# DLRM tower on one core: tables loaded in two pieces, pick banks alternating by set, and idle products on TensorE

**Trace summary.** The page is one execution under the profiler, slowest core; times in us unless marked ns, Lnnn a source line. Parts: engine busy times, 40 slices in busy tenths (PEclk is TensorE's granted clock), DMA queues, the critical chain, the costliest instruction groups (busy, mean ns, idle before and its releaser), DMA issues.

```text
span 445.8 us, 7240 instructions
## 1 busy us (share of the span) xinstructions
PE 373.7 (84%) x2848; PEld 346.6 (78%) x2848; DVE 169.7 (38%) x346; ACT 169.9 (38%) x392; POOL 297.9 (67%) x295
## 2 busy tenths in 40 slices
PE   0237689999999999999999999989999999999137
PEld 0236688988898988988898889877989889888036
DVE  3326453541536143712364335315261428201011
ACT  1122436421662256234642274216532462246101
POOL 5747787777777777777777777777777877730000
PEclk9976689999999999999999999999999999999759
DMA  8847531448435662554145924444256415210310
GB/s 167 184 153 206 167 112 54 131 109 81 122 91 140 84 121 60 158 98 133 49 150 99 129 56 133 106 86 118 80 149 93 116 49 164 70 30 1 104 28 2
DMA packets 37199, 46.61 MB, mean 105 GB/s; under 512 B 19359, under 2 KB 29223, under 8 KB 37166
## 3 DMA queue, kind: packets, MB, share of 16 engines
q1 hardware_dynamic: 26590, 26.73, 27.6%
q0 software_dynamic: 9216, 18.89, 15.5%
q10 hardware_dynamic: 1360, 0.53, 0.5%
HBM read 37.27 MB, written 8.86 MB: 103 GB/s over the span
## 4 chain that ended last, share of the span: by engine, by line
PE 66%; DMA 15%; SPq 9%; ACT 4%; issue 4%; DVE 2%
PE dot_ps L328 26%; PE pick_ps L309 16%; DMA dots<-in_tbl 10%; PE tail_ps L352 8%; PE tail_ps L360 6%; PE feat_ps L297 5%; DMA scratch<-dots 4%; SPq L215 4%; PE tail_ps L349 4%; SPq L201 2%; ACT feats L516 2%; PE tail_ps L365 2%; DMA h<-scratch 1%; SPq L203 1%; DVE pairs_lo L438 1%
## 5 line engine op out<-in xcount | busy, mean ns | idle before, releaser
L284 POOL DMA_INDIRECT rows<-in_tbl,idx x288 | 297.1, 1032 | 96.0 <-issue 83.5
L309 PE MATMUL pick_ps<-onehot,parts 125*128 125x256 f32 x1024 | 141.3, 300 | 41.1 <-DVE parts L443 29.8
L309 PEld LDWEIGHTS pick_ps<-onehot,parts 125*128 125x128 f32 x1024 | 134.9, 206 | 45.4 <-issue 19.6
L421 DVE TENSOR_SCALAR onehot<-ids_bc,row_of 125x512 fp32r<-125x512 int32 x256 | 113.0, 496 | 60.3 <-PE pick_ps L309 53.4
L328 PE MATMUL dot_ps<-feats 128*118 128x108 f32 x1024 | 120.8, 269 | 8.6 <-issue 8.0
L328 PEld LDWEIGHTS dot_ps<-feats 128*118 128x118 f32 x1024 | 112.0, 182 | 17.6 <-issue 13.5
L527 ACT COPY dots<-dot_ps 54x216 f32<-54x216 f32 x256 | 85.2, 333 | 46.8 <-PE dot_ps L328 40.5
L516 ACT COPY feats<-pick_ps 128x512 f32<-128x512 f32 x32 | 25.8, 808 | 78.8 <-PE pick_ps L309 78.8
L411 DVE COPY feats<-feat_ps 128x512 f32<-128x512 f32 (+1 forms) x40 | 25.5, 638 | 62.1 <-PE feat_ps L297 62.1
L297 PE MATMUL feat_ps<-ident,rows 128*128 128x128 f32 x288 | 42.1, 273 | 0.7 <-DVE feats L411 0.7
L430 DVE TENSOR_SCALAR h<-tail_ps,bias 128x256 f32<-128x256 f32 x24 | 11.6, 484 | 67.6 <-PE tail_ps L352 44.7
(11 more groups left out here) (26 smaller groups left out, 110.3 us busy)
## 6 DMA issues: line engine op xcount, KB each, us to landing
ids_bc<-in_ids_t SPq DMA_DIRECT2D x32, 256.0 KB, 9.2
scratch<-dots SPq DMA_DIRECT2D x32, 182.2 KB
rows<-in_tbl,idx POOLq DMA_INDIRECT x288, 4.2
dots<-in_tbl SPq DMA_DIRECT2D x6, 500.0 KB
scratch<-dots SPq DMA_DIRECT2D x32, 87.8 KB
h<-scratch SPq DMA_DIRECT2D x96, 27.0 KB
dense_t<-in_dense SPq DMA_DIRECT2D x8, 128.0 KB, 7.7
rows<-in_tbl SPq DMA_DIRECT2D x2, 500.0 KB
```

The source lines that it names most:

```text
L284: pool.indirect_dma_start(out=rows[:, i, slot, :], out_offset=None, in_=tables[f][:, :], in_offset=bass.IndirectOffsetOnAxis(ap=idx[:, t, ...
L309: mm = pe.matmul(pick_ps[:, t, 0:COLS], parts[:, 2 * k + t, part, c, :], onehot[:, n % RING, t * COLS:(t + 1) * COLS], start=(c == 0 and p ...
L421: nc.vector.tensor_scalar(onehot[:, n % RING, :], ids_bc[0:PICK_K, k, :], row_of[0:PICK_K, c:c + 1], None, ALU.is_equal).then_inc(onehot_r ...
```

**Starting point.**

- median of 3 runs: 448.57 us (447.6 to 448.67)
- profiled execution: 447.58 us, span 445.8 us
- TensorE busy in matmuls: 373.7 us (84%)
- GpSimd busy: 297.9 us (67%)
- VectorE, ScalarE busy: 169.7 us, 169.9 us (38% each)
- chain that ended last: PE 66%, DMA 15%, SyncE's queue 9%, ACT 4%
- mean granted clock of TensorE: 0.954
- one duo of the steady stretch (150 to 197.44 us): 47.44 us, TensorE busy 45.28 us, 36 gathers
- TensorE's waits for cut tables, 0 to 100 us: 29.8 us
- granted clock, 425 to 435 us: 0.50

**Reference program.**

```python
# ids: 2048 x 26; tables: 26 of 1000 to 125000 rows x 128; dense: 2048 x 128
combined = concatenate([dense[:, None, :]] + [tbl_f[ids[:, f]] for f in range(26)], axis=1)   # 2048 x 27 x 128
interactions = einsum('bfd,bgd->bfg', combined, combined)
z = concatenate([dense, interactions[:, iu0, iu1]], axis=1)     # 351 pairs above the diagonal
h = concatenate([z, dense], axis=1)                             # 2048 x 607
h = maximum(h @ W_top1 + b_top1, 0.0)                           # 512
h = maximum(h @ W_top2 + b_top2, 0.0)                           # 256
y = h @ W_top3                                                  # 2048 x 1
```

**Modification.** Each of the eight tables is loaded by two DMAs, of 112 and of 13 partitions. A set of picks writes both its tables into one PSUM bank, and sets alternate between two banks; TensorE goes through all chunks of the first table and then of the second. The turns of the next tile stand behind banks 2 to 6 of a dot tile instead of 3 to 7, and those of the first tile stand between the first picks. Pairs come back, and are cut to a high and a low part, in three pieces with a semaphore each. In the last duo ScalarE's queue issues half of the DMAs. The sum of the dense weights moves ahead of the second pair of cuts, and the copies of the pair weights behind the last picks. TensorE gets 28 idle products before the first set of picks, 8 before each of the next three, and 36 before the last layers, into a bank of the dots.

```diff
--- before.py
+++ after.py
@@ -26,6 +26,7 @@
 PICK_ROWS = 1000
 PICK_CHUNKS = 8
 PICK_K = PICK_ROWS // PICK_CHUNKS
+EVEN_K = PICK_K // 16 * 16
 GATHERED = [f for f in range(TABLES) if f not in PICKED]
 GATHERS = len(GATHERED)
 
@@ -37,6 +38,10 @@
 ROW_BUFS = 3
 TB = 4
 BATCHES = -(-GATHERS // TB)
+
+FIRST = 2
+
+IDLE_FIRST, IDLE_SETS, IDLE_LAST = 28, 8, 36
 RING = 12
 
 
@@ -63,6 +68,11 @@
 L3_STEP = L2_STEP + H2 // P
 
 assert PK == KB * FEATS + REST and SHIFTS == KB * PCHUNKS + 1
+
+
+def turned_after(k):
+
+    return range(2 * k, min(2 * k + 2, BATCHES))
 
 
 def batch_slots(b):
@@ -149,7 +159,7 @@
         dot_done = sem("dot_done")
         dot_out = sem("dot_out")
         scratch_in = [sem(f"scratch_in{k}") for k in range(2)]
-        pairs_in = [sem(f"pairs_in{k}") for k in range(2)]
+        pairs_in = [sem(f"pairs_in{c}") for c in range(PCHUNKS)]
         hi_ready = sem("hi_ready")
         lo_ready = sem("lo_ready")
         tail_done = sem("tail_done")
@@ -173,6 +183,28 @@
         def y_views(u):
             src = tail_ps[(u * STEPS + L3_STEP) % 2][0:1, 0:COLS]
             return y[:, u % 2, :].rearrange("o (s l) -> o l s", l=LANES), src.rearrange("o (l s) -> o l s", l=LANES)
+
+        def shared(u):
+
+            return u == DUOS - 1
+
+        def send_lane(eng, u, lane):
+
+            low, l = HALF * (lane // 2) + FEATS * (lane % 2), lane % 2
+            to = scratch[u % 2, lane, 0:FEATS * ROW].rearrange("(a x) -> a x", x=ROW)
+            eng.dma_start(to[:, 0:FEATS * Q], dots[low:low + FEATS, l * FEATS:(l + 1) * FEATS, :].rearrange("a b q -> a (b q)")
+                          ).then_inc(scratch_in[u % 2], 16)
+            eng.dma_start(to[:, FEATS * Q:], dots[low:low + FEATS, l * FEATS:l * FEATS + SHIFTS, :].rearrange("a b q -> a (b q)")
+                          ).then_inc(scratch_in[u % 2], 16)
+
+        def take_piece(eng, u, c, kk):
+
+            k = c * KB + kk + 1 if kk < KB else SHIFTS
+            src = scratch[u % 2, :, k * Q:k * Q + FEATS * (ROW + Q)].rearrange("l (a x) -> a l x", x=ROW + Q)[:, :, 0:Q]
+            low, high = (FEATS * kk, FEATS * (kk + 1)) if kk < KB else (KB * FEATS, PK)
+            if kk == KB:
+                src = src[c * REST:(c + 1) * REST, :, :]
+            eng.dma_start(pairs_t[low:high, c, :].rearrange("a (l q) -> a l q", l=LANES), src).then_inc(pairs_in[c], 16)
 
         block = ctx.enter_context(nc.Block())
 
@@ -187,37 +219,29 @@
                 sp.dma_start(dense_t[:, u % 2, :], dense[:, u * COLS:(u + 1) * COLS]).then_inc(dense_in[u % 2], 16)
 
             def load_table(n):
-                sp.dma_start(stage[n % len(stage)], tables[PICKED[n]].rearrange("(k c) d -> k c d", c=PICK_CHUNKS)
-                             ).then_inc(table_in[n], 16)
+
+                to, src = stage[n % len(stage)], tables[PICKED[n]].rearrange("(k c) d -> k c d", c=PICK_CHUNKS)
+                for low, high in ((0, EVEN_K), (EVEN_K, PICK_K)):
+                    sp.dma_start(to[low:high, :, :], src[low:high, :, :]).then_inc(table_in[n], 16)
 
             def send_dots(u):
-
                 if u >= 2:
-                    sp.wait_ge(pairs_in[u % 2], (u // 2) * 16 * (SHIFTS - 1 + PCHUNKS))
+                    for c in range(PCHUNKS):
+                        sp.wait_ge(pairs_in[c], (u - 1) * 16 * (KB + 1))
                 sp.wait_ge(dot_out, (u + 1) * 2 * BANKS)
                 for lane in range(LANES):
-                    low, l = HALF * (lane // 2) + FEATS * (lane % 2), lane % 2
-                    to = scratch[u % 2, lane, 0:FEATS * ROW].rearrange("(a x) -> a x", x=ROW)
-                    sp.dma_start(to[:, 0:FEATS * Q], dots[low:low + FEATS, l * FEATS:(l + 1) * FEATS, :].rearrange("a b q -> a (b q)")
-                                 ).then_inc(scratch_in[u % 2], 16)
-                    sp.dma_start(to[:, FEATS * Q:], dots[low:low + FEATS, l * FEATS:l * FEATS + SHIFTS, :].rearrange("a b q -> a (b q)")
-                                 ).then_inc(scratch_in[u % 2], 16)
+                    if not shared(u) or lane % 2 == 0:
+                        send_lane(sp, u, lane)
 
             def take_pairs(u):
                 sp.wait_ge(scratch_in[u % 2], (u // 2 + 1) * 16 * 2 * LANES)
                 if u >= 1:
 
                     sp.wait_ge(tail_done, (u - 1) * STEPS + L3_STEP)
-                for k in range(1, SHIFTS + 1):
-                    src = scratch[u % 2, :, k * Q:k * Q + FEATS * (ROW + Q)].rearrange("l (a x) -> a l x", x=ROW + Q)[:, :, 0:Q]
-                    if k < SHIFTS:
-                        c, low = (k - 1) // KB, FEATS * ((k - 1) % KB)
-                        sp.dma_start(pairs_t[low:low + FEATS, c, :].rearrange("a (l q) -> a l q", l=LANES), src
-                                     ).then_inc(pairs_in[u % 2], 16)
-                    else:
-                        for c in range(PCHUNKS):
-                            sp.dma_start(pairs_t[KB * FEATS:PK, c, :].rearrange("a (l q) -> a l q", l=LANES),
-                                         src[c * REST:(c + 1) * REST, :, :]).then_inc(pairs_in[u % 2], 16)
+                for c in range(PCHUNKS):
+                    for kk in range(KB + 1):
+                        if not shared(u) or (c + kk) % 2 == 0:
+                            take_piece(sp, u, c, kk)
 
             def store(u):
                 sp.wait_ge(tail_out[(u * STEPS + L3_STEP) % 2], (u * STEPS + L3_STEP) // 2 + 1)
@@ -275,7 +299,7 @@
                 if t == 1:
                     pool.wait_ge(w1_summed, 1)
                 if t == 2:
-                    pool.wait_ge(low_cut, PICKS)
+                    pool.wait_ge(low_cut, len(stage))
                 for b in range(BATCHES):
                     if t >= ROW_BUFS:
                         pool.wait_ge(feat_done, (t - ROW_BUFS) * BATCHES + b + 1)
@@ -298,18 +322,21 @@
                 mm.then_inc(feat_done, 1)
 
             def pick_set(u, k):
+
                 s = u * SETS + k
-                if s >= 1:
-                    pe.wait_ge(pick_out, s)
-                for c in range(PICK_CHUNKS):
-                    n = s * PICK_CHUNKS + c
-                    pe.wait_ge(onehot_ready, n + 1)
-                    for t in range(2):
+                if s >= 2:
+                    pe.wait_ge(pick_out, s - 1)
+                for t in range(2):
+                    for c in range(PICK_CHUNKS):
+                        n = s * PICK_CHUNKS + c
+                        if t == 0:
+                            pe.wait_ge(onehot_ready, n + 1)
                         for part in range(2):
-                            mm = pe.matmul(pick_ps[:, t, 0:COLS], parts[:, 2 * k + t, part, c, :],
+                            mm = pe.matmul(pick_ps[:, s % 2, t * COLS:(t + 1) * COLS], parts[:, 2 * k + t, part, c, :],
                                            onehot[:, n % RING, t * COLS:(t + 1) * COLS],
                                            start=(c == 0 and part == 0), stop=(c == PICK_CHUNKS - 1 and part == 1))
-                    mm.then_inc(pick_done, 1)
+                        if t == 1:
+                            mm.then_inc(pick_done, 1)
 
             def dot_tile(t, between):
                 u, i = t // 2, t % 2
@@ -342,12 +369,13 @@
 
             def layers(u):
                 pe.wait_ge(dense_in[u % 2], 16 * (u // 2 + 1))
-                pe.wait_ge(hi_ready, u + 1)
-                pe.wait_ge(lo_ready, u + 1)
                 for n in range(H1 // P):
                     to = tail_free(u, n)[:, 0:COLS]
                     pe.matmul(to, w1_dense[:, n * P:(n + 1) * P], dense_t[:, u % 2, :], start=True, stop=False)
                     for c in range(PCHUNKS):
+                        if n == 0:
+                            pe.wait_ge(hi_ready, u * PCHUNKS + c + 1)
+                            pe.wait_ge(lo_ready, u * PCHUNKS + c + 1)
                         for weights, values in ((w1_hi, pairs_hi), (w1_hi, pairs_lo), (w1_lo, pairs_hi)):
                             mm = pe.matmul(to, weights[:, c, n * P:(n + 1) * P], values[:, c, :],
                                            start=False, stop=(c == PCHUNKS - 1 and weights is w1_lo))
@@ -368,38 +396,42 @@
             def nothing(k):
                 pass
 
+            def idle_turns(count):
+
+                for _ in range(count):
+                    pe.matmul(dot_ps[0][:, 0, :], ident[:, :], ident[:, :], start=True, stop=True)
+
             pe.wait_ge(ident_ready, 1)
             for k in range(SETS):
+                idle_turns(IDLE_FIRST if k == 0 else IDLE_SETS)
                 pe.wait_ge(low_cut, 2 * (k + 1))
                 pick_set(0, k)
-            for b in range(BATCHES):
-                feat_batch(0, b)
+                for b in turned_after(k):
+                    feat_batch(0, b)
             pe.wait_ge(pads_zero, 1)
             for u in range(DUOS):
                 t = 2 * u
 
                 def turn_next(k):
-                    if k >= BANKS - BATCHES:
```

(83 more changed lines are left out.)

**Forecast.** The prediction took TensorE and GpSimd as both full before, with GpSimd, able to lose only 5.8 us, limiting TensorE's gain. 11 + 6.7, about 17 us from 448.6, gave 431.5 us, range 424 to 440.

**Effect.** The edit saved 3.5% of the run time.

The changed kernel took 432.56 us (median of 4 runs, 431.78 to 433.93) against 448.57 us: a ratio of 0.9653, 95% interval 0.9616 to 0.9689, so about 16 us faster. A fourth run of the kernel before was a slow one (456.34 us) and is left out. The profiled execution has a span of 429.6 us (before 445.8 us).

The account below looks back on a forecast made before the run.

Parts of the forecast that it names:

- GpSimd's stream full before and after: Steady stretch: GpSimd full with 297.1 us in gathers and 83.5 us in issue gaps; it can lose only 5.8 us.
- The path from the last gather to the last dots: Last gather near 388 us lands 4 us later; last turns, one bank and last dot tile then end near 402 us.
- TensorE alone could gain about 23 us: Waits for pick evictions (6.6 us) and before second dot tile (6.0 us) go; split loads take 10 us off the start.
- Sharing the last stores and loads between two queues, 4.5 us: Behind the dots: sharing SyncE's eight stores and fifteen loads with ScalarE removes about half of the issue, 4.5 us.
- High and low parts in pieces, 1.2 us: Behind the dots: making high and low parts by piece gives 1.2 us more.
- Idle products, 1 us: Last layers, which begin at 1.2 GHz: idle products give perhaps 1 us.
- The way to a slower end: Picks in two passes: TensorE waits up to 1.5 us for VectorE in 28 sets, 42 us, so 455 us; slower 0.03.
- the first part, put at 11 us: Up to the end of the dots: they end near 402 us instead of 413.6, 11 us.
- the second, put at 6.7: Behind the dots: shared issue 4.5 us, high and low parts by piece 1.2 us, idle products 1 us; 6.7 us.

**Why the total was right, and which steps were not.**

**The main cause.** The gain of 16 us has two parts: the dots end 12.2 us earlier, and what follows them takes 4.0 us less. In the first part two things add up: the last gather is 6.2 us earlier, and the last dot tile starts 6.6 us behind it instead of 12.7. TensorE's work for a duo got shorter: between 60 and 395 us the waits for the eviction of picks (7.7 us) are gone, and those before the second dot tile fell from 7.0 us to 1.0. And GpSimd lost its single stop of 5.8 us.

TensorE's share alone gains: with a stop of 8.2 us put into the changed kernel at 29 us, the last gather came at 394.2 us, no earlier than the 393.6 of the kernel before, and still the last dot tile started 6.7 us earlier than there (399.6 against 406.2) and the time was 438.1 us against 449.5. GpSimd's share gains only on top of it: with the stop alone taken out of the kernel before, the time stayed at 450.2 us against 449.5, and in the changed kernel the stop moves the last dot tile by 5.6 us.

Before, TensorE ended last: a duo took it 47.4 to 47.7 us (the duos between 74 and 169 us) without a wait for rows, just the 47.6 us that 36 gathers take. Its new order needs 44.5 us where the gathers are far enough ahead (measured with tables loaded whole, up to 202 us), but the gathers keep their pace. So a duo can't get shorter; TensorE only closes up to the gathers, and GpSimd is the limit of the changed kernel. Leaving out 13 of its 288 gathers, with all other work kept, gave 420.3 us instead of 432.6. Which of the changes to TensorE's order brings how much (the alternating pick banks, the passes by table, the earlier turns) was not taken apart by a run.

**GpSimd's stream full before and after: right.** The prediction read that from gathers and gaps that fill the run, 297.1 + 83.5 us. It put the last gather near 388 us and the end of the dots near 402; the trace has 387.4 and 401.4. The waits of TensorE, and the row on the page with the gathers' issues (the last number is us from issue to landing), say the same:

```profile
PE feat_ps L321 <- DMA rows<-in_tbl,idx: 14.7, 11, 3.2
PE dot_ps L355 <- issue: 1.0, 5, 0.2
```

```profile
rows<-in_tbl,idx POOLq DMA_INDIRECT x288, 2.8
```

The first two lines are the changed kernel's TensorE waits from 60 to 395 us (us, times, longest); in the kernel before there was no wait for rows in that stretch. The Trainium skill, page "Perfetto Trace Analysis", section "DMA Instruction — SWDGE (GPSIMD)", says that the recorded end of such an instruction is that of writing descriptors, not of the data. The trace agrees: a gather is recorded for 1031 ns and lands 2.8 us after its issue (median). So what is full here is GpSimd's own stream, while the DMA engines are busy 0.45 to 0.49 of the time between 64 and 364 us.

**The path from the last gather to the last dots: right number, wrong link.** The prediction let the last landing, at about 392 us, start the last turns. In the trace TensorE's last wait for rows, 1.74 us long, ends at 364.17 us, when the rows of a gather started at 361.33 us have landed (first the chain that ended last, then TensorE's timeline):

```profile
361.33 2.80 DMA rows<-in_tbl,idx
```

```profile
364.17 0.66 PE L321 MATMUL feat_ps<-ident,rows 128*128 128x128 f32 x4 [1.74 <-DMA rows<-in_tbl,idx]
```

From there TensorE works through picks, layers and dots without another such wait; the last dot tile starts at 394.00 us. The 20 gathers behind the one of 361.33 us go out 1.3 us apart, and TensorE waits for none of them. So GpSimd held TensorE back duo after duo up to 364 us, and the last 30 us before the last dot tile are TensorE's own. That the two ways gave the same 402 us was luck.

**TensorE alone could gain about 23 us (10 at the start, 12.6 from two kinds of waits), but GpSimd doesn't follow: right in kind.** The start was better than the 10 us estimated: first dots at 47.7 us instead of 64.0. With tables loaded whole they came at 62.2 us, and the kernel took 430.6 us, no longer than with the split. Fourteen microseconds on the engine that isn't the limit were worth nothing. What TensorE's changes brought without an earlier GpSimd is the 6.7 us at the last dot tile told above. Part of TensorE's slack went a second way, as two windows of the changed kernel and its timeline show. A window row gives its bounds and length, the busy time of TensorE, its weight loads, VectorE, ScalarE and GpSimd, the granted clock, the DMA share and GB/s.

```profile
172.00:174.00 2.00, 0.00 (x0) 0.00 (x0) 1.18 (x3) 0.00 (x0) 1.70 (x2) 0.93 0.48 126
174.00:176.00 2.00, 1.53 (x7) 1.53 (x8) 0.00 (x0) 0.38 (x1) 1.38 (x3) 0.50 0.41 103
```

```profile
174.47 1.12 PE L321 MATMUL feat_ps<-ident,rows 128*128 128x128 f32 x4 [3.20 <-DMA rows<-in_tbl,idx]
175.24 6.41 PE L335 MATMUL pick_ps<-onehot,parts 125*128 125x256 f32 x32
181.48 0.39 PE L321 MATMUL feat_ps<-ident,rows 128*128 128x128 f32 x2
181.62 4.08 PE L335 MATMUL pick_ps<-onehot,parts 125*128 125x256 f32 x32
```

With a wait of 3.20 us for rows the clock fell to 0.50 and stayed there up to 180 us, and a pick set took 6.41 us instead of 4.08.

**Sharing the last stores and loads between two queues, 4.5 us: more than three times too much.** The prediction took about half of the issue time of 23 DMAs, and 0.7 us of the 4.5 us that it put to the stores' issue are ScalarE's last evictions (413.61 to 414.32 us in the kernel before). With all of the DMAs put back on one queue the stretch from the last eviction to the landed pairs grew from 13.0 to 14.3 us only. The eight stores aren't limited by their issue: they took 8.2 us on two queues and 7.5 on one, so the time was in the transfer. Only the loads, twelve of 27 KB and three of 9 KB, gained (6.8 to 4.8 us). The Trainium skill, page "DMA: Bandwidth & Descriptors", section "Rules for kernel authors", says that spreading DMAs over issuing engines saves issue time and adds no bandwidth; this case agrees: the loads gained the issue time, the stores, which wait for their transfer, gained nothing.

**High and low parts in pieces, 1.2 us: near.** From the last landed piece to the first product that needs it took 1.0 us instead of 2.1. What the prediction left out: the products of the first two pieces run while the third is on its way, and the stretch from that product to the end took 11.9 us instead of 13.5. These 1.6 us made up for part of what the sharing fell short. The three terms, 1.3 + 1.1 + 1.6, are the 4.0 us of the second part.

**Idle products, 1 us: worth nothing.** Without the 88 idle products (176 instructions in the trace) the kernel took 433.6 us against 432.6, within the spread, with the way behind the dots at 26.2 us against 26.6. The last 36 end at 410.5 us, the pairs are complete near 415, and the clock falls to 1.2 GHz at about 416 all the same. The ones at the start do speed up picks (the last three sets took 4.1 us each, without idle products 5.5, 4.1 and 5.1 us), but TensorE had slack there, and the first dots came 1.8 us later with them.

**The way to a slower end** (picks in two passes starving on one-hots) didn't happen: no TensorE wait for a one-hot stands in the trace after.

**The sum.** That 17 us met the measured 16 was partly luck: the first part, put at 11 us, was 12.2, the second, put at 6.7, was 4.0, and the two errors offset each other in part.

**What to carry to other kernels.**

Ask of every engine how long its stream would take if nobody stopped it, gaps of issue included: an engine shown "67% busy" was full here up to its last gather, since 0.3 us of issue lay between two instructions and the last 50 us hold no gather. Where two engines are both near full, a change to one is worth only the distance to the other; price it by cutting a little work from the suspected limit, as the 13 gathers did. Before halving the issue time of a group of DMAs, check whether the last one ends with its issue or with its transfer.

**What the hardware showed beyond that.**

- Loads of 125 partitions come more slowly than the same table in 112 and 13. The last three table copies of ScalarE, which wait on the loads, start at 41.36, 47.33 and 52.42 us with whole tables and at 33.78, 36.24 and 38.85 us in the changed kernel: 5 to 6 us apart against about 2.5. SyncE had issued the last of these loads by 31.0 and by 26.1 us, so it took about 21 us to land against about 13. The Trainium skill, page "DMA: Bandwidth & Descriptors", section "Why a DMA increments its semaphore by 16 and not by 1", says that such a load uses the largest number of engines, up to 16, that divides the outer sizes of both its sides. By an estimate from that rule this is 5 for 125 partitions and 16 for 112; the spacing agrees in direction.
- The granted clock fell to 0.50 (1.2 GHz) after short waits of TensorE too. After waits of 1.74 us (ended at 364.17 us) and 2.40 us (316.07 us) the next pick set took 5.57 us, after 3.20 us (174.47 us) it took 6.41 us, and otherwise 4.08 us. At the wait of 3.20 us the clock fell inside the wait, near 173.7 us. At the end of the kernel it fell after the wait, near 416 us, on the products that count; the 36 idle products had ended 3.6 us before the first of those, and bought nothing.
